# Output stage in place over x1 in 20 buffers, second store of each group issued from ScalarE's queue

**Profiler page.** One profiled execution on the slowest core, in us unless ns is written; L12 is line 12 of the kernel. 1 busy time (PEld: TensorE's weight loads), 2 busy tenths in 40 slices (PEclk: granted clock), 3 DMA queues, 4 the chain that ended last, 5 costly groups with the idle time before them and its releaser, 6 DMA issues.

```text
span 1973.0 us, 65778 instructions
## 1 busy us (share of the span) xinstructions
PE 1745.3 (88%) x28602; PEld 848.8 (43%) x28602; DVE 1542.0 (78%) x2489; ACT 1210.0 (61%) x1220; POOL 866.3 (44%) x538
## 2 busy tenths in 40 slices
PE   3999999999999999999999999999999994434444
PEld 2555555555555555555555555555555552000000
DVE  3688888888888888888888888888888876666667
ACT  2466666666666666666666666666666654666678
POOL 4455555555555555555555555555555542000000
PEclk9999999999999999999999999999999996555555
DMA  7244444444444444444444444445333223999999
GB/s 173 75 123 124 127 128 130 130 130 130 127 126 127 127 127 127 127 126 127 129 130 130 130 130 130 130 130 138 91 88 87 57 66 130 387 423 423 423 369 314
DMA packets 100245, 318.04 MB, mean 161 GB/s; under 512 B 11104, under 2 KB 45024, under 8 KB 86688
## 3 DMA queue, kind: packets, MB, share of 16 engines
q1 hardware_dynamic: 100000, 314.19, 52.9%
HBM read 191.99 MB, written 122.16 MB: 159 GB/s over the span
## 4 chain that ended last, share of the span: by engine, by line
PE 82%; DMA 10%; ACT 5%; DVE 2%; SPq 1%; issue 1%; POOL 0%; ACTq 0%; POOLq 0%; DVEq 0%
PE conv L459 77%; DMA out_dram<-Y 5%; PE sums L483 3%; DMA out_dram<-S 2%; ACT Y L646 2%; DMA out_dram<-F 2%; PE stat L472 1%; SPq L427 1%; ACT S L646 1%; ACT F L646 1%; ACT Y L654 1%; DMA XA<-in_x 1%; ACT S L654 0%; DVE Y L939 0%; DMA MB<-mask_dram 0%
## 5 line engine op out<-in xcount | busy, mean ns | idle before, releaser
L459 PE MATMUL conv<-XH,wst 64*64 64x496 f16 (+3 forms) x18432 | 1058.7, 378 | 2.5 <-DVE wst L872 2.5
L459 PEld LDWEIGHTS conv<-XH,wst 64*64 64x64 f16 x18432 | 532.0, 107 | 508.4 <-issue 53.6
L689 POOL TENSOR_TENSOR X<-X,H 128x1024 f32<-128x1024 f32 x128 | 360.7, 2818 | 610.0 <-DVE H L800 610.0
L459 PE MATMUL conv<-XL,wst 64*64 64x496 f16 (+3 forms) x9216 | 546.6, 379 | 0.0
L459 PEld LDWEIGHTS conv<-XL,wst 64*64 64x64 f16 x9216 | 264.0, 107 | 222.3 <-issue 2.4
L572 ACT ACTIVATE F<-conv,both 128x1024 f32<-128x1024 f32 x128 | 154.3, 1205 | 314.2 <-PE conv L459 314.2
L582 ACT ACTIVATE S<-conv,both 128x1024 f32<-128x1024 f32 x128 | 154.3, 1205 | 311.5 <-PE conv L459 306.8
L816 DVE SCALAR_TENSOR_TENSOR Y<-MB,Y 128x1024 f32<-128x1024 f16 x128 | 285.6, 2266 | 2.4 <-DMA MB<-mask_dram 2.4
L538 PE MATMUL conv<-MA,wst 32*128 32x512 f16 x256 | 131.1, 616 | 158.2 <-ACT Y L646 74.4
L680 POOL TENSOR_TENSOR XL<-XN,XH 128x1024 f16<-128x1024 f32 x128 | 261.1, 2063 | 14.9 <-ACT XH L564 14.9
L696 POOL TENSOR_TENSOR pw<-ve,power 128x4 f32<-128x4 f32 x67 | 131.1, 1957 | 155.7 <-DVE ve L784 155.7
(11 more groups left out here) (116 smaller groups left out, 1234.4 us busy)
## 6 DMA issues: line engine op xcount, KB each, us to landing
X<-in_x SPq DMA_DIRECT2D x128, 512.0 KB, 6.6
x_dram<-X SPq DMA_DIRECT2D x52, 1024.0 KB, 5.8
X<-x_dram SPq DMA_DIRECT2D x34, 1024.0 KB, 11.8
XA<-in_x SPq DMA_DIRECT2D x128, 256.0 KB, 7.4
MB<-mask_dram SPq DMA_DIRECT2D x128, 256.0 KB, 4.0
out_dram<-Y SPq DMA_DIRECT2D x64, 512.0 KB, 8.1
out_dram<-F SPq DMA_DIRECT2D x32, 512.0 KB, 8.1
out_dram<-S SPq DMA_DIRECT2D x32, 512.0 KB, 8.5
```

The lines of the kernel that those rows point to most:

```text
L459: last = mm(square(to)[:, top:bottom, left:right], wst[rows_of(from_half), TAPS * wpart + tap, outs], source.rearrange("p (a b) -> p a b", ...
L689: nc.gpsimd.tensor_tensor(at, at, pixels(H, h), ALU.add).then_inc(s["x1_ready"], 1)
```

**Timings so far.**

| what | us |
|---|---|
| median of 3 runs | 1976.18 |
| lowest, highest | 1974.09, 1977.09 |
| the profiled execution's own time | 1974.79 |
| its span | 1973.0 |
| TensorE busy in the span | 1745.3 (88%) |
| VectorE busy | 1542.0 (78%) |
| ScalarE busy | 1210.0 (61%) |
| stores to the output and fetches in the chain that ended last | DMA 10% |

**Task.**

```python
x = x + _L0_conv_ref(_gn(x), conv_w, conv_b, h0)   # 3x3 convolution, gates, recurrence over 64 steps
x = x + _L1_conv_ref(_gn(x))                       # masked batch norm

# _L1_conv_ref(x):
x1 = x.sum(axis=1)
m = x1 != 0
...                                  # mean and var per channel over the masked pixels
inv = 1.0 / jnp.sqrt(var + EPS)
xn = x * inv[None, :, None, None]
out = jnp.where(m[:, None, :, :], xn, x)
...                                  # pixel (0, 0) of padded images is scaled too
```

**Patch.** Results are written over x1 itself, so each of the buffers with x1 is also a buffer for results. F and S now hold gains alone, in turn by group, and a gain waits only for VectorE to have used the gain of two groups earlier. The halves of Y become two more buffers with x1, fetched early once the squares of the last groups are done: 20 buffers. A buffer takes its next group only when its result is stored, so SyncE issues the fetch into it three groups behind: after its store of group p it waits for both stores of group p - 3 and then fetches group p + 17. The second of the two stores of a group goes to ScalarE's queue, after ScalarE's `add_mean`.

```diff
@@ -22,9 +22,10 @@
 LAST = 8
 RESIDENT = XRING + LAST
 LOOP_END = GROUPS - RESIDENT
-EARLY = 6
+EARLY = 8
 KEPT = RESIDENT + EARLY
 BLOCKS = 16
+FETCH_LAG = 3
 GN_EPS, BN_EPS = 1e-5, 1e-3
 XSCALE = 512.0
 WSCALE = 4096.0
@@ -188,7 +189,7 @@
         s = {n: sem(n) for n in names}
         loaded = [sem(f"loaded{n}") for n in range(XRING)]
         mask_out = [sem(f"mask_out{p}") for p in range(2)]
-        out_stored = [sem(f"out_stored{n}") for n in range(4)]
+        out_stored = [sem(f"out_stored{n}") for n in range(KEPT)]
         masks_in, spread_again_in = sem("masks_in"), sem("spread_again_in")
         back_in = [sem(f"back_in{n}") for n in range(KEPT)]
 
@@ -202,9 +203,9 @@
 
         spread = wst[:, 0:BLOCKS, :].rearrange("p (v c) o -> p v c o", v=4)
 
-        def results(p):
-
-            return (F[:, :, :], S[:, :, :], Y[:, 0:TILES, :], Y[:, TILES:2 * TILES, :])[p % 4]
+        def gains(p):
+
+            return (F, S)[p % 2]
 
         def group_at(p):
 
@@ -217,7 +218,9 @@
 
             return (XN[:, :, :].rearrange("p k x -> p (k x)"), XA[:, :, :].rearrange("p k x -> p (k x)"),
                     flat(XH)[:, 0:TILES * PX], flat(XL)[:, 0:TILES * PX],
-                    Tc[:, :, :].rearrange("p k x -> p (k x)"), H[:, :, :].rearrange("p k x -> p (k x)"))[n]
+                    Tc[:, :, :].rearrange("p k x -> p (k x)"), H[:, :, :].rearrange("p k x -> p (k x)"),
+                    Y[:, 0:TILES, :].rearrange("p k x -> p (k x)"),
+                    Y[:, TILES:2 * TILES, :].rearrange("p k x -> p (k x)"))[n]
 
         def x1_flat(p):
 
@@ -416,23 +419,27 @@
 
             sp.dma_start(MA[:, :, :], mask_dram.rearrange("(s q) r x -> (q r) s x", q=BLOCKS)).then_inc(masks_in, 16)
 
+            for n in range(6, 8):
+                sp.wait_ge(s["sq_done"], NT - TILES * (7 - n))
+                fetch_early(n)
+
             def fetch_x1(p):
-                sp.wait_ge(s["t_done"], TILES * (p - KEPT + 1))
+                sp.wait_ge(out_stored[p % KEPT], 32 * (p // KEPT))
                 sp.dma_start(x1_flat(p), x1_dram[group_at(p)]).then_inc(back_in[p % KEPT], 16)
 
             def put(p):
                 sp.wait_ge(s["out0_ready"], p + 1)
                 sp.wait_ge(s["out1_ready"], p + 1)
-                for image in range(2):
-                    sp.dma_start(images_of(out_v, At(None, group_at(p)), image), results(p)[rows_of(image)])\
-                        .then_inc(out_stored[p % 4], 16)
+                sp.dma_start(images_of(out_v, At(None, group_at(p)), 0),
+                             x1_flat(p)[rows_of(0)].rearrange("c (k x) -> c k x", k=TILES))\
+                    .then_inc(out_stored[p % KEPT], 16)
 
             for p in range(GROUPS):
-                if p + KEPT < GROUPS:
-                    fetch_x1(p + KEPT)
                 put(p)
-            for stored in out_stored:
-                sp.wait_ge(stored, 32 * (GROUPS // 4))
+                if 0 <= p - FETCH_LAG < GROUPS - KEPT:
+                    fetch_x1(p - FETCH_LAG + KEPT)
+            for n, stored in enumerate(out_stored):
+                sp.wait_ge(stored, 32 * len(range(n, GROUPS, KEPT)))
 
         @block.tensor
         def _(pe):
@@ -641,24 +648,34 @@
                 for k in range(TILES):
                     n = TILES * p + k
                     act.wait_ge(s["bc2_done"], n + 1)
-                    if k == 0 and p >= 4:
-                        act.wait_ge(out_stored[p % 4], 32 * (p // 4))
-                    nc.scalar.activation(results(p)[:, k, :], conv[:, n % 3, :], ACT.Identity,
+                    if p >= 2:
+                        act.wait_ge(s["t_done"], TILES * (p - 2) + k + 1)
+                    nc.scalar.activation(gains(p)[:, k, :], conv[:, n % 3, :], ACT.Identity,
                                          scale=kept_of(g, k, coef_c), bias=kept_of(g, k, coef_a))\
                         .then_inc(s["gain_ready"], 1)
 
             def add_mean(p):
 
                 act.wait_ge(s["t_done"], TILES * (p + 1))
-                at = results(p)[:, 1, :]
+                at = x1_tile(p, 1)
                 nc.scalar.activation(at, at, ACT.Identity, bias=kept_of(At(None, group_at(p)), K_MEAN + 1))\
                     .then_inc(s["out1_ready"], 1)
+
+            def put_second(p):
+
+                act.wait_ge(s["out0_ready"], p + 1)
+                act.wait_ge(s["out1_ready"], p + 1)
+                act.dma_start(images_of(out_v, At(None, group_at(p)), 1),
+                              x1_flat(p)[rows_of(1)].rearrange("c (k x) -> c k x", k=TILES))\
+                    .then_inc(out_stored[p % KEPT], 16)
 
             gain(0)
             for p in range(1, GROUPS):
                 gain(p)
                 add_mean(p - 1)
+                put_second(p - 1)
             add_mean(GROUPS - 1)
+            put_second(GROUPS - 1)
 
         @block.gpsimd
         def _(pool):
@@ -935,11 +952,11 @@
                     dve.wait_ge(s["gain_ready"], TILES * p + k + 1)
                     if k == 0 and x1_arrived(p):
                         dve.wait_ge(back_in[p % KEPT], x1_arrived(p))
-                    at = results(p)[:, k, :]
-                    v.scalar_tensor_tensor(at, x1_tile(p, k), kept_of(g, K_MEAN + k), at, ALU.subtract, ALU.mult)\
+                    at = x1_tile(p, k)
+                    v.scalar_tensor_tensor(at, at, kept_of(g, K_MEAN + k), gains(p)[:, k, :], ALU.subtract, ALU.mult)\
                         .then_inc(s["t_done"], 1)
                 dve.wait_ge(s["t_done"], TILES * p + 1)
-                at = results(p)[:, 0, :]
+                at = x1_tile(p, 0)
                 v.tensor_scalar(at, at, kept_of(g, K_MEAN), None, ALU.add).then_inc(s["out0_ready"], 1)
 
             for p in range(GROUPS):
```

**Outcome.** The edit cost 0.61% of the run time.

The changed kernel takes 1985.83 us (median of 5 runs, 1984.79 to 1992.07) against 1975.46 us for the kernel before: a ratio of 1.0061, with a 95% interval of 1.0043 to 1.0080. It is slower by about 10 us (0.6%), where the prediction had 1958 us. The profiled execution's span is 1983.0 us.

What follows compares the result with a forecast made beforehand. Transfers bound the kernel until 1900 us, then ScalarE. ScalarE's sum (1947 plus an 8.1 us store, 1955) and the DMA's (1950 to 1966) nearly meet: span near 1956, plus 1.8, gives 1958 us, range 1943 to 1984.

Steps and rivals of the forecast that it cites:

- gains would stop waiting for stores, and ScalarE run ahead: Output stage: without four result buffers, gains no longer wait for stores; ScalarE runs ahead through up to 20 resident groups.
- ScalarE paces the stretch with stores alone at the end of the kernel before: After 1900 us, only stores left: ScalarE paces 11 groups in 40 us, three activations each; rate falls to 313 GB/s.
- this poor stretch would get shorter: Store-only end of the kernel before: ScalarE running ahead pushes stores forward and leaves fetches for later, shortening it.
- ScalarE would need 4.3 us a group, with 0.7 us for an issue, and be done at 1947: Output stage: three activations of 1.20 us plus a 0.7 us issue per group; 64 groups from 1672 end at 1947.
- The 0.7: ScalarE's added issue per group: about 0.7 us, if a pair's 1.96 us on SyncE splits evenly under less load.
- 8.1 us after ScalarE's end the last store would land: Kernel's end: after ScalarE's last group at 1947, a store of 8.1 us lands at 1955.
- the failed step: Kernel's end: sums for ScalarE (1955) and DMA (1950, or 1966 at 400 GB/s) nearly meet, so span near 1956 us.
- the DMA would need 113 MB at 424 GB/s, or 400 for a mix with many stores: Output stage: 64 stores and 44 fetches from 1683 end at 1950 at 424 GB/s, or 1966 at 400.
- The rival: ScalarE's issue costs 1.4 us under a full queue, a group 5.0; kernel about 2000 us; slower in all 0.18.

**Why the prediction was wrong.**

The main cause of the slower time is the split of a group's two halves over two queues. A result is stored as two halves, partitions 0 to 63 and 64 to 127; the changed kernel leaves the first on SyncE's queue and puts the second on ScalarE's. With the results in place and both stores on SyncE's queue the kernel took 1959.37 us, 0.76% less than before (0.59 to 0.92%); with the split added it takes 0.61% more than before (0.43 to 0.80%). With the split alone on the kernel before it took 1991.17 us, 0.91% more. So the part in place gains, and the split costs more than that gain. The gain lies at the end: with one queue the rate stays at 416 to 423 GB/s from 1710 to 1950, where the kernel before moves 313 from 1900 on.

How the split costs: stores that all read one half of the partitions move 201 to 208 GB/s, at a DMA share of 0.94 to 0.98, which looks like full load. This was measured by itself: the stores of the stage alone, on one queue, ran at 207 GB/s from one half, 338 from the halves in turn, and 406 from all 128 partitions. In the changed kernel ScalarE's queue, which holds second halves only, gets ahead: at 1856 it is nine groups in front, and its stores land 9.3 us after issue, SyncE's after 21.0. SyncE's queue has a fetch of 1,024 KB to carry beside each first half, and issues that fetch only when the result of three groups earlier is stored; SyncE stood in this wait for 140 us in all, against 80 us with both stores on its queue. What stays behind on SyncE's queue at the end is first halves alone: the last result is ready at 1948.7 us, and the rate is 313 to 329 GB/s from 1940 to 1955, 288 until 1960, and 206 to 208 until 1975, with the span's end at 1983.0.

The account, by rates and lengths of the windows, against the run with both stores on SyncE's queue (spans 1983.0 and 1958.6, so 24.4 us): from 1710 to 1940 the changed kernel moved 93.7 MB at 405 to 411 GB/s, for which 423 GB/s need 221.6 us instead of 230, so 8.4 us; from 1940 to 1960 it moved 6.3 MB, 5.1 us more than at 420 GB/s; from 1960 it moved 3.8 MB in 23.0 us, 13.9 us more than at 420. The other run's own end loses 3.6 us in the same way, which leaves 23.8 of the 24.4 us. This says where the time went. For the 13.9 us the reason is shown, as the rate is that of one half alone; for the 8.4 us it is not (see what stays open).

The steps of the prediction in turn:

- That gains would stop waiting for stores, and ScalarE run ahead. Right. From 1678 to 1885 a group took 4.13 to 4.15 us instead of about 5.0.
- That ScalarE paces the stretch with stores alone at the end of the kernel before, and that this poor stretch would get shorter. Right in part. With nothing to hold ScalarE up, stores of the halves in turn still ran at only 335 to 338 GB/s, so ScalarE's pace was not the only limit near 313. With one queue the poor stretch did go; with two a worse one took its place.
- That ScalarE would need 4.3 us a group, with 0.7 us for an issue, and be done at 1947. The pace is near: the issue takes 0.60 to 0.64 us, after 0.74 for the first. The 0.7 was partly luck, since an even half of the 1.96 us for a pair is 0.98 and the lower load was assumed. That the last activation ends at 1948.7 is luck too: at 4.14 us a group it would have been near 1937. But from about 1888 on VectorE waited for fetches, and a group took about 5 us, since the fetches waited for SyncE's late stores.
- That 8.1 us after ScalarE's end the last store would land. Wrong, and this is the first half of the failed step. The forecast took the store that ScalarE issues last for the last of all. SyncE still had 0.5 MB stores queued, six of them not even issued, and the end came 34 us after the last result.
- That the DMA would need 113 MB at 424 GB/s, or 400 for a mix with many stores, whatever queue they came from. This is the other half of the failed step. With one queue the sum held: 1950 to 1966 forecast, 1958.6 measured, at 416 to 423 GB/s from 1710 to 1950 after a slow start. With two it did not: the last stretch ran at 206 GB/s, since stores that read only one half of the partitions are slower, and the forecast treated all bytes alike.
- The rival, that an issue costs ScalarE 1.4 us under a full queue and a group 5.0 us, for about 2000 us. Not what happened: the issue never became dear. The kernel was slower for a reason that the prediction did not name.

The Trainium skill's page "SBUF — State Buffer", section "Door 1: The DMA port swizzle", says that partitions 0 to 63 reach 8 of the 16 DMA ports of the memory and 64 to 127 the other 8. The runs here agree: 207 GB/s for one half against 406 for all partitions. The Trainium skill's page "DMA: Bandwidth & Descriptors", section "Issuing engines are not separate DMA queues", says that transfers issued from several engines run on the same DMA engines, so that a second issuer saves only issue time. The trace agrees: at a share of 1.02 the two queues together moved 405 to 411 GB/s, no more than the 423 of one.

What stays open. The 8.4 us in the stretch with fetches: with the split alone on the kernel before, the two queues stayed in step and the rate still fell from 422 to 414 GB/s, so part of this loss goes with a second queue even without a drift, and no run shows why. When the halves took turns on the two queues, the end no longer ran at 206 GB/s but at 280 to 395, and the kernel still took 1981.99 us; that the two queues then sometimes store the same half is only argued. How much of SyncE's lag comes from its wait for the store of three groups earlier is not known either, as no run with two queues changed it; with the same wait and both stores on one queue the kernel was faster than before. Last, stores of the halves in turn from one queue ran at 335 to 338 GB/s where nothing else had been on the queue, but at 416 to 420 GB/s at the end of the run with the in-place stage and one queue, where the stores landed 10 to 12 us after issue instead of 5.6. A deeper backlog, in which stores of both halves overlap more, would account for it, but no run varied the backlog alone.

**What to carry to other kernels.**

When a store covers only half of the partitions, its partner for the other half should be in flight with it: here one half alone ran at 207 GB/s. Keep the two on one queue, one behind the other (338 GB/s with stores alone), and better still lay the data out so that one transfer covers all 128 partitions (406 GB/s). Two queues that carried unlike loads drifted nine groups apart here with 20 buffers, and stayed in step with four; the backlog of the slower one then set the end. So a sum of bytes over one rate has to ask what is left on each queue when the engines are done.

**What the runs showed of the hardware that was not expected.**

- Stores alone on one queue, 512 KB each in 4 KB rows: 207 GB/s from 64 partitions, 338 from the two halves in turn, 406 from 128 partitions. The DMA share was 0.98, 1.00 and 1.02, so the share hardly tells a rate of 207 from one of 406.
- A store of 512 KB issued from ScalarE cost it 0.60 to 0.64 us (0.74 for the first) even with the DMA at a share of 1.02, while SyncE's issues of the same size stretched to 2.43 us each (9.72 us for four) behind its own backlog.
